# Adjacency products between a tile's two value halves, and row conversion one tile ahead, in a graph network's preparing stage

### Which function is being tuned?

```
x = 2048 x 512, adj = 2048 x 2048            # float32
h = max(layernorm(x), 0)
x = x + L0(h, adj, W_seq, a1, a2, W_out, b_out)    # L1, L2, L3 follow in the same way

# L0, N = 2048, 16 heads of 32
seq    = (h @ W_seq).reshape(N, 16, 32)
score1 = einsum('nhd,d->hn', seq, a1)
score2 = einsum('nhd,d->hn', seq, a2)
scores = leaky_relu(score1[:, :, None] + score2[:, None, :], 0.2) + (1 - adj) * -65500
attn   = softmax(scores, axis=-1)
hidden = einsum('hij,jhd->ihd', attn, seq).reshape(N, 512) @ W_out + b_out
L0     = elu(hidden)
```

### What was edited?

On TensorE, from the second tile on, the order of a tile becomes first value half, `group`, both halves of `adjacency`, second value half; for the first tile, `adjacency` comes ahead of both value halves. ScalarE converts the rows of the next tile ahead of evicting this tile's values, and takes the square root of the next chunk's variance after that eviction. VectorE makes the mark of the next tile between the two evictions of the transposed adjacency; at the end it compares the row counts before the last of those evictions, and copies the last part of `arow` after both writes of `ecol`.

```diff
@@ VectorE
                 group(t)
-                for s in range(2):
-                    transposed(t, s)
+                transposed(t, 0)
                 if t + 1 < NT:
                     rowless(t + 1)
-            group(NT)
-            dve.tensor_scalar(k.ecol[:, 0:NT], k.rowcnt[:], 0.0, None, ALU.is_equal).then_inc(cleared, 1)
+                if t == NT - 1:
+                    dve.tensor_scalar(k.ecol[:, 0:NT], k.rowcnt[:], 0.0, None, ALU.is_equal).then_inc(cleared, 1)
+                transposed(t, 1)
             dve.wait_ge(cleared, 1)
             dve.tensor_scalar(k.ecol[:, NT:2 * NT], k.ecol[:, 0:NT], -1.0, 1.0, ALU.mult, ALU.add)
+            group(NT)
@@ ScalarE
             for t in range(NT):
-                straight(t)
-                if t % CH == 0 and t + CH < NT:
-                    root(t // CH + 1)
+                if t == 0:
+                    straight(t)
                 if t + 1 < NT:
                     h_transposed(t + 1)
                 if t + 2 < NT:
                     normed(t + 2)
+                if t + 1 < NT:
+                    straight(t + 1)
                 values(t)
+                if t % CH == 0 and t + CH < NT:
+                    root(t // CH + 1)
@@ TensorE
-            def value(t):
+            def value(t, s):
                 pe.wait_ge(hT_made, t + 1)
-                for s in range(2):
-                    if t:
-                        pe.wait_ge(v_taken, 2 * (t - 1) + s + 1)
...
             def adjacency(t, s):
                 if t:
                     pe.wait_ge(a_taken, 2 * (t - 1) + s + 1)
+                else:
+                    pe.wait_ge(a8_made, 1)
...
                 if t + 1 < NT:
                     turn(t + 1)
-                value(t)
-                group(t)
-                for s in range(2):
-                    adjacency(t, s)
+                if t == 0:
+                    for s in range(2):
+                        adjacency(t, s)
+                    value(t, 0)
+                    value(t, 1)
+                    group(t)
+                else:
+                    value(t, 0)
+                    group(t)
+                    for s in range(2):
+                        adjacency(t, s)
+                    value(t, 1)
             group(NT)
```

More of the change, by code:

```diff
@@ L299, in turn @@
                 last.then_inc(h_turned, 1)
-            def value(t):
+            def value(t, s):
                 pe.wait_ge(hT_made, t + 1)
-                for s in range(2):
-                    if t:
-                        pe.wait_ge(v_taken, 2 * (t - 1) + s + 1)
[L306 to L310, removed]
+                if t:
+                    pe.wait_ge(v_taken, 2 * (t - 1) + s + 1)
+                else:
+                    pe.wait_ge(folded, 2 * s + 2)
+                for f in range(KT):
+                    last = pe.matmul(psV[s][:, 0:HD + H], hT[t % 3][:, f, :], w[:, f, s, :], start=(f == 0), stop=(f == KT - 1))
+                last.then_inc(v_done, 1)
             def group(t):
```

### What does the profiler show before the change?

The page is one execution under the profiler, slowest core; times in us unless marked ns, Lnnn a source line. Parts: engine busy times, 40 slices in busy tenths (PEclk is TensorE's granted clock), DMA queues, the critical chain, the costliest instruction groups (busy, mean ns, idle before and its releaser), DMA issues. The chain is left out here.

```text
span 1323.0 us, 42517 instructions
## 1 busy us (share of the span) xinstructions
PE 1252.8 (95%) x19431; PEld 984.7 (74%) x19442; DVE 946.0 (72%) x1296; ACT 855.6 (65%) x901; POOL 88.2 (7%) x85
## 2 busy tenths in 40 slices
PE   4996999999999998999889999998999999999998
PEld 3885999999999994666689999998444444444443
DVE  6767999999999997755688888877665684332011
ACT  4676999999999973555699998995574352000000
POOL 0000000000000003320000000000000002331000
PEclk9997999999999998999899999999899999999999
DMA  9853111101011101100101100100700000000111
GB/s 349 306 181 133 34 66 35 66 35 66 35 39 62 34 3 72 41 33 26 66 35 36 36 36 36 36 4 21 276 1 0 1 1 1 0 0 8 40 40 40
DMA packets 25530, 76.99 MB, mean 58 GB/s; under 512 B 2912, under 2 KB 5856, under 8 KB 20224
## 3 DMA queue, kind: packets, MB, share of 16 engines
q1 hardware_dynamic: 25360, 74.40, 15.6%
HBM read 61.61 MB, written 12.78 MB: 56 GB/s over the span
## 5 line engine op out<-in xcount | busy, mean ns | idle before, releaser
L521 ACT ACTIVATE neg<-abc,bc 128x2048 int8<-128x2048 f32 x289 | 550.5, 1989 | 3.5 <-DMA abc<-a_dram 2.6
L784 PE MATMUL att_ps<-pair,AT 128*128 128x66 f16 x4096 | 371.8, 193 | 11.7 <-DVE pair L591 8.8
L784 PEld LDWEIGHTS att_ps<-pair,AT 128*128 128x128 fp8e4 x4096 | 369.5, 98 | 12.3 <-DVE pair L591 8.9
L786 PE MATMUL att_ps<-pair,neg 128*128 128x132 f16 x4096 | 371.9, 222 | 0.0
L786 PEld LDWEIGHTS att_ps<-pair,neg 128*128 128x128 fp8e4 x4096 | 370.6, 97 | 0.0
L780 PE MATMUL att_ps<-pair,pos 128*128 128x66 f16 x4096 | 263.7, 193 | 7.2 <-DVE pos L630 2.4
L780 PEld LDWEIGHTS att_ps<-pair,pos 128*128 128x128 fp8e3 (+1 forms) x4096 | 262.0, 97 | 7.9 <-DVE pair L584 3.1
L780 PE MATMUL att_ps<-pair,neg 128*128 128x66 f16 x4096 | 263.6, 194 | 0.0
L780 PEld LDWEIGHTS att_ps<-pair,neg 128*128 128x128 fp8e3 (+1 forms) x4096 | 262.0, 99 | 0.5 <-issue 0.5
L627 DVE TENSOR_TENSOR neg<-neg,AT 128x2048 int32<-128x2048 int32 (+1 forms) x104 | 220.5, 2121 | 7.2 <-ACT neg L521 7.0
L617 DVE TENSOR_SCALAR neg<-abc,bc 128x2048 uint8<-128x2048 f32 x95 | 120.3, 1279 | 1.5 <-DMA abc<-a_dram 1.4
(11 more groups left out here) (236 smaller groups left out, 1449.2 us busy)
## 6 DMA issues: line engine op xcount, KB each, us to landing
abc<-a_dram SPq DMA_DIRECT2D x24, 1024.0 KB, 4.7
abc<-in_adj SPq DMA_DIRECT2D x8, 1024.0 KB, 8.4
stage<-in_adj SPq DMA_DIRECT2D x8, 1024.0 KB, 7.3
X<-in_x SPq DMA_DIRECT2D x4, 1024.0 KB, 14.8
a_dram<-a SPq DMA_DIRECT2D x16, 256.0 KB, 5.9
x_dram<-x1b SPq DMA_DIRECT2D x16, 256.0 KB, 2.0
X<-x_dram SPq DMA_DIRECT2D x4, 1024.0 KB, 10.0
S<-a_dram SPq DMA_DIRECT2D x4, 1024.0 KB, 14.2
```

Source lines behind the costliest of these rows:

```text
L521: last = act.activation(neg[:, c, :].bitcast(I8), abc[h % 2][:], ACT.Sign, bias=k.bc[:, 0, c, h:h + 1])
L784: pe.matmul(ps[:, bank, o:o + 2 * W], k.AT8[:, c, cols].bitcast(FP8), pair[b][:, c, 0].rearrange("p l w -> p (l w)"), start=first, stop=la ...
L786: last = pe.matmul(ps[:, bank, o:o + 4 * W], neg[:, c, cols].bitcast(FP8), pair[b][:, c, 1:3].rearrange("p s l w -> p (s l w)"), start=Fal ...
```

### How long did it take before?

| What | Value |
|---|---|
| time, median of 3 runs (lowest to highest) | 1324.07 us (1323.63 to 1325.83) |
| profiled execution, and its span | 1324.82 us, 1323.0 us |
| mean granted TensorE clock, share of full | 0.977 |
| busy TensorE, VectorE, ScalarE over the span | 95%, 72%, 65% |
| busy TensorE in the first four of 40 slices, tenths | 4, 9, 9, 6 |
| DMA in the first four slices, GB/s | 349, 306, 181, 133 |
| one tile's turn to the next one's in the middle of the stage, on TensorE | 85.54 to 90.88 us |
| one conversion of 128 adjacency rows (`straight`), ScalarE | 1.91 us, and 0.20 us for its sums |
| eviction of one value half, ScalarE | 0.39 us and 0.19 us |

### Did it help?

The kernel needs nearly the same time, 0.34% more.

The changed kernel takes 1328.24 us (median of 10 runs, 1324.46 to 1330.17), the kernel before 1323.85 us (median of 10, 1319.57 to 1326.14). The ratio is 1.0034 with a 95% interval of 1.0023 to 1.0046: slower, by 3.0 to 6.1 us. The profiled executions have spans of 1326.5 and 1323.0 us.

What follows compares the result with a forecast made beforehand. TensorE was taken to bound this stage. The terms 3.1 + 0.9 - 0.6 - 0.8 gave +2.6 us, rounded down for overlap to 1326.3 us; range 1321.0 to 1328.4 us.

Steps and rivals of the forecast that it cites:

- The wait: Preparing stage: ScalarE stands at the fourth conversion before evicting the third tile's values, so the fourth tile's products come about 3.1 us later.
- The slow half: After some 4 us of idleness TensorE may run the fourth tile's first half more slowly, an estimated 0.9 us on average.
- The 1.4 us won at the start: Third tile's 1.41 us wait for a norming behind a square root goes; first tiles come about 1.4 us sooner, then swallowed.
- The square roots: Later square roots stretch a tile from 5.34 to 5.74 us; removing this for two such tiles was counted as 0.6 us.
- The end: Stage's end: the score row's copy no longer stands behind 2.36 us of adjacency evictions and comes about 0.8 us sooner.
- The rounding down to 1326.3 us: The sum of +2.6 us was rounded down, for what overlaps, to a forecast time of 1326.3 us.
- The other side: If the wait at 37.45 us is no DMA wait or ends sooner: 2.8 us gained, 1321.3 us; chance of faster 0.20.

### Why was the prediction right?

- **Main cause: shown.** The changed kernel is slower, by 3.0 to 6.1 us, because ScalarE, which works its list in order, now takes up the fourth conversion ahead of evicting the third tile's values, and that conversion waits for the store of the first converted rows to leave its buffer. The store lands at 37.4 us before and 37.5 us after. Before, the wait cost ScalarE 1.45 us of slack; in the new order it holds the eviction, and with it TensorE, for 4.28 us. With a fourth buffer for converted rows, which takes this wait away, the new order takes 1321.03 us, 0.9973 of the kernel before (0.9964 to 0.9982), while the same buffer in the old order leaves the time as it was (ratio 1.0, 0.9991 to 1.0008). With three buffers and only the third tile's eviction put back ahead of that one conversion, the fourth tile's first value half starts at 35.53 us instead of 39.99.
- **The wait, priced at 3.1 us.** The fourth tile's products were to start at 40.1 us instead of 37.01. They started at 39.99 us: 2.98 us later.
- **The slow half, priced at 0.9 us: too small.** It was priced as an average, for a half that "may" be slow, and the prediction shows no row for it. After the gap the half took 3.76 us, at a granted clock of 0.52 over its first 2 us, where the next took 2.05; with 36 products whose results nothing reads put into the gap it took 2.00 us. From the start of this half to the sixth tile's turn it is 46.70 - 39.99 = 6.71 us, before 41.90 - 37.01 = 4.89: 1.82 us more, twice the price. This is the term that was mis-sized.
- **The 1.4 us won at the start.** The fifth tile's turn, the last one ahead of the wait, came at 35.11 us instead of 36.57, 1.46 us sooner, and the wait swallowed it, as forecast.
- **The square roots, priced at 0.6 us.** From the sixth tile's turn to the sixteenth's, the last, it took 96.22 - 41.90 = 54.32 us before and 100.57 - 46.70 = 53.87 us after: 0.45 us won. The two tiles of 5.74 us are gone, but an undisturbed tile now takes 5.39 us (from a turn at 84.41 us to the next at 89.80) instead of 5.34, a cost that the prediction did not have.
- **The end, priced at 0.8 us.** From the last turn to the copy of the score row it is 112.02 - 100.57 = 11.45 us, before 12.45: 1.0 us won.
- **The sum.** With the measured terms it is 2.98 + 1.82 - 0.45 - 1.0 = 3.35 us, which is what the last copy of the score row shows and lies within the measured 3.0 to 6.1 us. The prediction's terms gave 2.6 us: the slow half is 0.9 us short, and the misses of the other three come to 0.2 us the other way. The rounding down to 1326.3 us had no ground.
- **How right.** The mechanism and the direction came as forecast. The size did so only just: 1328.24 us lies 0.16 us inside the upper end of the range, and a time slower by more than 0.2%, which is what came, had been given a chance of 0.34 against 0.46 for one within 0.2%.
- **The other side.** Without the wait only the gains were to remain, 1.4 + 0.6 + 0.8 = 2.8 us. With the fourth buffer the last copy of the score row came 2.81 us sooner than before: 1.36 us were won up to the sixth tile's turn, 0.44 from there to the last turn and 1.01 behind it.

### What carries over to other kernels?

On an engine that works in order, an operation drawn ahead brings its waits ahead of everything it passed. Before moving one, look at its start in the trace: the 1.45 us of idle time in front of this one, which no engine explained, was the landing of a transfer, and it did not come sooner when it was asked for sooner. Compare that time with the new place's deadline, and take the buffer's wait away first where it is late; a buffer that is worth nothing in the old order can decide whether the new one is faster or slower.

### What did the runs show that had not been expected?

The length of a gap alone does not tell whether the clock falls. In a later stage TensorE idles for the same time before the same turn, in the kernel before

```profile
528.27 1.12 PE L901 MATMUL h_psT<-ident,h 128*128 128x128 f32 x4 [2.56 <-ACT h L965]
```

and in the changed kernel with its gap filled with products:

```profile
531.98 0.66 PE L918 MATMUL h_psT<-ident,h 128*128 128x128 f32 x4 [2.55 <-ACT h L982]
```

The windows view of the 2 us from there shows the lower clock in the first and the full one in the second:

```profile
528.20:530.20 2.00, 1.93 (x9) 1.93 (x10) 1.93 (x4) 1.09 (x3) 1.09 (x1) 0.51 0.00 0
531.90:533.90 2.00, 1.92 (x11) 1.32 (x12) 1.93 (x4) 1.10 (x3) 1.09 (x1) 1.00 0.00 0
```

In the preparing stage shorter gaps were enough. With the third tile's eviction put back ahead of the fourth conversion, TensorE idled 1.53 us and soon after 0.20 us and then took 3.33 us for a half; the windows view of that run shows the clock at half:

```profile
39.00:41.00 2.00, 1.63 (x17) 1.45 (x18) 2.00 (x4) 1.39 (x3) 0.00 (x0) 0.82 1.05 425
41.00:43.00 2.00, 2.00 (x8) 1.59 (x6) 1.90 (x4) 1.94 (x4) 0.00 (x0) 0.50 0.95 348
```

The rest of the kernel, which no edit touches, does not take the same time in every run. In the profiled executions it was, from the first attention product to the end of the span, 1323.0 - 120.5 = 1202.5 us before, 1202.8 in the changed kernel, 1203.8 with the fourth buffer, but 1199.2 with the eviction put back and 1197.5 with the gap filled. With the eviction put back, 3.7 us were won between the first product of the later layers' stage and the first one of the stage behind it: 1109.88 - 927.23 = 182.65 us, before 1112.12 - 925.79 = 186.33. The first 10 us of this part are, in the kernel before

```profile
925.79:935.79 10.00, 9.22 (x24) 5.64 (x25) 6.29 (x16) 3.60 (x6) 0.00 (x0) 0.57 0.99 327
```

and with the eviction put back:

```profile
927.23:937.23 10.00, 8.44 (x33) 5.87 (x34) 6.29 (x16) 4.94 (x9) 0.00 (x0) 0.80 0.88 268
```

TensorE works there behind 5.6 us of idleness in both, at a clock of 0.57 and 0.80 on average over the window. With the gap filled this part took 1111.76 - 927.60 = 184.16 us, so 2.2 of that kernel's 5.0 us were won there. So these two kernels' whole times lie lower than the ends of their preparing stages would have them (1.1 and 4.7 us later than before at the first attention product), and the stage's rows, not the whole time, carry their verdicts. Over their whole spans both have a mean granted clock of 0.983, the kernel before 0.977; why it was higher was not tried.
